# Normalised rows of two attentions made by ScalarE instead of VectorE

### Which function is being tuned?

```python
def _layer_norm(x, scale, offset):
    mu = jnp.mean(x, axis=-1, keepdims=True)
    var = jnp.var(x, axis=-1, keepdims=True)
    return (x - mu) * jax.lax.rsqrt(var + LN_EPS) * scale + offset

def _cross_attention(q_in, kv_in, wq, bq, wk, bk, wv, bv, wo, bo, bias_k, bias_v):
    ...
    logits = jnp.einsum('bqhk,bthk->bhqt', qh, kh) / scale
    weights = jax.nn.softmax(logits, axis=-1)
    ctx = jnp.einsum('bhqt,bthk->bqhk', weights, vh).reshape(b, q_len, H * K)
    return ctx @ wo + bo

def _forward(x, xf_1, xf_2, ...):
    res = x
    h = _layer_norm(x, ln1_scale, ln1_offset)
    x = res + _cross_attention(h, xf_1, ...)
    res = x
    h = _layer_norm(x, ln2_scale, ln2_offset)
    x = res + _cross_attention(h, xf_2, ...)
    h = _layer_norm(x, ln_mlp_scale, ln_mlp_offset)
    h = jax.nn.gelu(h @ w_fc1 + b_fc1, approximate=False) @ w_fc2 + b_fc2
    return x + h
```

### Which lines change?

ScalarE makes xn as x * rstd + shift. GpSimd makes shift = (-mean) * rstd with two more operations on 128x1, and VectorE's wait for TensorE and its operation for xn are gone from the attentions. On ScalarE the new operation stands after the exponential of a tile and ahead of the copies of its pT. The MLP's layer norm is unchanged.

```diff
@@ gpsimd
+            pool.memset(minus[:], -1.0).then_inc(fills, 1)
...
+            def rstd_and_shift(n):
+
+                m = ln_of1(n)
+                pool.wait_ge(ln_mv, m + 1)
+                pool.tensor_tensor(ve[:], mv[:, 1:2], eps1[:], ALU.add).then_inc(ln_eps, 1)
+                pool.tensor_tensor(minus_mean[:], mv[:, 0:1], minus[:], ALU.mult).then_inc(ln_eps, 1)
+                pool.wait_ge(ln_eps, TILES + 2 * (n - 1))
+                pool.tensor_tensor(rstd[:], ve[:], expo[:], ALU.pow).then_inc(ln_rstd, 1)
+                pool.wait_ge(ln_rstd, m + 1)
+                pool.tensor_tensor(shift[:], minus_mean[:], rstd[:], ALU.mult).then_inc(ln_shift, 1)
...
-                rstd_of(ln_of1(n), eps1[:])
+                rstd_and_shift(n)
                 x_plus_bias(n - 2, 0)
...
@@ scalar
+            def normal1(n, p, i):
+
+                act.wait_ge(hT_mm, n - 1)
+                act.wait_ge(ln_shift, n - 1)
+                nc.scalar.activation(xn[p][:], X[:, bass.ds(i, 1), :].rearrange("p a d -> p (a d)"), ACT.Identity,
+                                     bias=shift[:], scale=rstd[:]).then_inc(ln_done, 1)
...
                             exp1(n + p)
                         if last and p == 0 and layer + 1 == LAYERS:
                             hTm_copies(0)
+                        if not last or layer + 1 < LAYERS:
+                            normal1(n + p + 2, p, p if last else 2 * b + p + 2)
                         pT_copies(n + p)
                         if not last:
                             hT_copies(n + p + 2, p, layer)
...
@@ vector
                         if first and p == 0:
                             first_tile(layer)
-                            dve.wait_ge(hT_mm, n + 1)
-                            ln_normal(xn[0][:], tile_of(2), ln_of1(n + 2))
                             continue
...
-                        if not mlp:
-                            dve.wait_ge(hT_mm, n + 1)
-                            ln_normal(xn[p][:], tile_of(ahead), ln_of1(n + 2))
                         if mlp or not (last and p == 1):
                             weights(n)
```

More of the change, by code:

```diff
@@ L52 @@
 SCALE0, SCALE1 = HD ** -0.5, K ** -0.5
-N_FILLS = 8
+N_FILLS = 9
 WARM_UPS = 12
@@ L103, in build @@
         rstd = sb("rstd", [P, 1])
+        minus, minus_mean, shift = (sb(n, [P, 1]) for n in ("minus", "minus_mean", "shift"))
         stats4, mv4 = sb("stats4", [P, HALF, 6]), sb("mv4", [P, HALF, 2])
@@ L239, in build @@
             sem(n) for n in ("ln_stats", "ln_mv", "ln_eps", "ln_rstd", "ln_done"))
+        ln_shift = sem("ln_shift")
         bqs_done, kT0_mm, kT0_out, v0_mm, v0_out, q0_mm, q0_out, kblk_done = (
@@ L338, in _ @@
             pool.memset(eps1[:], EPS1).then_inc(fills, 1)
+            pool.memset(minus[:], -1.0).then_inc(fills, 1)
             pool.memset(vblk[:], 0.0).then_inc(fills, 1)
             pool.memset(sx[:, :, S2:KEYS], 0.0).then_inc(fills, 1)
-            pool.wait_ge(fills, 6)
+            pool.wait_ge(fills, 7)
             pool.memset(vblk[0:S2, :, :, 2 * HD:2 * HD + 1], 1.0).then_inc(fills, 1)
-            pool.wait_ge(fills, 7)
+            pool.wait_ge(fills, 8)
             pool.memset(vblk[S2:P, :, :, 2 * HD + 1:2 * HD + 2], 1.0).then_inc(fills, 1)
@@ L459, in _ @@
             for n in range(2, 4):
-                rstd_of(ln_of1(n), eps1[:])
+                rstd_and_shift(n)
                 x_plus_bias(n - 2, 0)
-            rstd_of(ln_of1(4), eps1[:])
+            rstd_and_shift(4)
             x_plus_bias(2, 0)
             with pool.Fori(5, TILES + 2) as n:
-                rstd_of(ln_of1(n), eps1[:])
+                rstd_and_shift(n)
                 x_plus_bias(n - 2, 0)
@@ L691, in attention, with pair @@
             def attention(layer):
-                def pair(n, first=False, last=False):
+                def pair(n, b, first=False, last=False):
                     for p in range(2):
@@ L720, in attention @@
                     oT0_copy(TILES - 1)
-                pair(n0, first=True)
+                pair(n0, 0, first=True)
                 with act.Fori(1, B - 1) as b:
-                    pair(b * 2 + n0)
-                pair(n0 + TILES - 2, last=True)
+                    pair(b * 2 + n0, b)
+                pair(n0 + TILES - 2, B - 1, last=True)
             attention(0)
```

### Where does the old version spend its time?

The page is one execution under the profiler, slowest core; times in us unless marked ns, Lnnn a source line. Parts: engine busy times, 40 slices in busy tenths (PEclk is TensorE's granted clock), DMA queues, the critical chain, the costliest instruction groups (busy, mean ns, idle before and its releaser), DMA issues.

```text
span 409.9 us, 6251 instructions
## 1 busy us (share of the span) xinstructions
PE 385.1 (94%) x2052; PEld 292.1 (71%) x2052; DVE 274.3 (67%) x428; ACT 190.0 (46%) x347; POOL 97.0 (24%) x162
## 2 busy tenths in 40 slices
PE   7999999999999898799999999999869899999997
PEld 6667667767676655566678888886536565689987
DVE  0685966968769468879994322325988989857361
ACT  1466666467556632322443556554434234556130
POOL 1030505325133404211111000000253322724100
PEclk8999999999999999899999999999989999999999
DMA  7922023032130220000000445370000000000101
GB/s 256 365 45 82 26 79 104 2 102 59 43 103 18 95 95 1 0 2 0 0 0 2 114 142 153 109 303 0 0 0 2 1 0 0 0 2 2 51 2 51
DMA packets 13061, 24.72 MB, mean 60 GB/s; under 512 B 5744, under 2 KB 7920, under 8 KB 12656
## 3 DMA queue, kind: packets, MB, share of 16 engines
q1 hardware_dynamic: 11952, 24.12, 18.1%
q10 hardware_dynamic: 1088, 0.31, 0.4%
HBM read 23.38 MB, written 1.05 MB: 60 GB/s over the span
## 4 chain that ended last, share of the span: by engine, by line
PE 77%; DVE 9%; ACT 5%; issue 4%; POOL 2%; DMA 2%; ACTq 0%; DVEq 0%; POOLq 0%
PE bank L1166 30%; PE s_banks L1166 27%; PE bank L1450 3%; PE s_banks L1231 3%; DMA hcols<-in_heads_dram 2%; PE s_banks L1171 2%; PE bank L1172 2%; PE bank L1173 2%; PE bank L1171 2%; PE s_banks L1173 2%; PE s_banks L1172 2%; DVE pxm L999 2%; DVE mx L983 1%; DVE sm L990 1%; DVE sx L979 1%
## 5 line engine op out<-in xcount | busy, mean ns | idle before, releaser
L1166 PE MATMUL bank<-VW,pT 128*128 128x256 f32 (+1 forms) x256 | 61.6, 394 | 2.8 <-ACT pT L668 2.2
L1166 PE MATMUL s_banks<-AC,hT 128*128 128x512 f32 (+1 forms) x128 | 57.6, 593 | 0.4 <-DVE sx L1015 0.4
L1166 PEld LDWEIGHTS bank<-VW,pT 128*128 128x128 f32 x256 | 48.9, 197 | 12.3 <-issue 3.2
L904 DVE COPY VW<-bank 64x512 f32 (+1 forms) x32 | 21.8, 682 | 44.5 <-PE bank L1166 44.3
L668 ACT COPY pT<-bank 128x512 f32<-128x512 f32 x32 | 17.6, 588 | 68.6 <-PE bank L1450 68.6
L1166 PEld LDWEIGHTS s_banks<-AC,hT 128*128 128x128 f32 x128 | 24.1, 190 | 24.4 <-issue 23.8
L366 POOL TENSOR_TENSOR ve<-mv,eps 128x1 f32<-128x1 f32 x22 | 4.2, 193 | 149.7 <-DVE mv L791 149.7
L1166 PE MATMUL bank<-ring,vT 128*128 128x256 f32 x128 | 34.3, 390 | 2.7 <-ACT AC L565 2.7
L1166 PE MATMUL s_banks<-ctxT,ring 128*128 128x256 f32 x128 | 32.5, 379 | 0.0
L840 DVE TENSOR_TENSOR scores_sb<-s_banks,mask 128x1024 f32<-128x1024 f32 x16 | 19.5, 1217 | 18.9 <-PE s_banks L1166 18.8
L1166 PE MATMUL bank<-ctxT,ring 128*128 128x256 f32 x128 | 30.5, 381 | 0.0
(11 more groups left out here) (144 smaller groups left out, 795.9 us busy)
## 6 DMA issues: line engine op xcount, KB each, us to landing
ring<-in_heads_dram SPq DMA_DIRECT2D x32, 512.0 KB, 3.5
fc<-in_fc_dram SPq DMA_DIRECT2D x2, 1024.0 KB, 6.1
X<-in_x_tok_dram SPq DMA_DIRECT2D x1, 1024.0 KB, 10.8
out_dram<-X SPq DMA_DIRECT2D x8, 128.0 KB, 1.9
xT<-in_xT_dram SPq DMA_DIRECT2D x1, 768.0 KB, 12.3
w<-in_w_dram SPq DMA_DIRECT2D x1, 640.0 KB, 5.5
rows<-in_rows_dram SPq DMA_DIRECT2D x4, 128.0 KB, 10.2
ctxT<-in_ctxT_dram SPq DMA_DIRECT2D x1, 256.0 KB, 2.8
```

The lines of the kernel that those rows point to most:

```text
L904: nc.vector.tensor_copy(VW[rows_to, 0::2, hp, :].rearrange("p b a d -> p b (a d)"), vw_ps(layer, w)[0:S2]).then_inc(vw_even_out, 1)
L1166: return nc.tensor.matmul(out, lhsT, rhs, start=(k == 0), stop=(k == n - 1), **kw)
```

### How fast was the old version?

| | |
|---|---|
| time, median of 3 runs | 411.73 us (411.49 to 413.86) |
| time of the profiled execution | 411.64 us |
| its span | 409.9 us |
| TensorE matmuls busy | 385.1 us (94%) |
| VectorE busy | 274.3 us (67%) |
| ScalarE busy | 190.0 us (46%) |
| GpSimd busy | 97.0 us (24%) |
| GpSimd, one operation on 128x1 (L366) | 193 ns mean |
| VectorE, one xn of 128x256 (L796), 14 of them | 325 / 329 / 2079 ns least, median, most |
| ScalarE, one copy of pT of 128x512 (L668) | 588 ns mean |
| pT turned by TensorE (L1450), matmul 128x128 | 286 ns mean |
| first cross attention, about | 145 to 200 us of the span |
| second cross attention, about | 284 to 345 us of the span |

### What happened to the run time?

Run time went up by 0.92%.

| | before | changed |
|---|---|---|
| median | 411.57 us (9 runs, 410.31 to 413.86) | 415.17 us (9 runs, 414.61 to 416.86) |
| ratio, 95% interval | | 1.0092 [1.0066, 1.0118] |
| the profiled execution, its span | 411.64 us, 409.9 us | 414.71 us, 412.9 us |

What follows compares the result with a forecast made beforehand. The prediction took TensorE to bound the first attention's steady tiles, with each attention's first tile deciding. It summed 411.7 + 1.5 (first attention's late copy) - 0.2 (end of the second) = 413.0 us, range 411.0 to 415.2.

Steps and rivals of the forecast that it cites:

- how late the copy comes: First tile of each attention: first copy of pT starts over 4 us late in the first, some 2 us in the second.
- the steady tiles gain nothing: First attention's steady tiles: TensorE is the bound; taking 0.33 us of xn from VectorE only lengthens its 1.59 us wait: gain 0.
- +1.5 us in the first attention: First attention's first tile: what remains of the late copy after TensorE's idle time and other waits hide part of it.
- 4.3 less 2.06 less 0.5: First attention: copy moves from 155.42 to near 159.7; 2.06 us of TensorE's idle time and about 0.5 us of other waits hide part.
- put at 0, as TensorE was idle for 3.92 us: Second attention's first tile: copy some 2 us late, covered by TensorE's 3.92 us of idle time before the next transposes: 0.
- The offsetting gain that was forecast: Second attention, tiles 2 and 3: GpSimd's split starts 0.4 us later; a gain elsewhere of as much offsets it: 0.
- The 0.2 us forecast for the end of the attention: End of the second attention, where VectorE sets the pace: gives back some 0.2 us.
- The strongest way to the other side: Second attention, tiles 2 and 3: VectorE reaches its weights before GpSimd's late split, gaining about 1.4 us each, for 410.3 us.

### Why the prediction missed

The forecast was 413.0 us, slower by 0.3%, and 415.2 us was measured, at the upper end of the range and with the right sign, but with a loss of 3.6 us where 1.3 was forecast.

**The main cause.** In the first tile of each attention ScalarE now waits for GpSimd's shift before it copies pT (the transposed softmax weights) out of PSUM, and everything of TensorE stands behind that copy. TensorE stands still, and its clock falls to the lower level for the matmuls behind. With one such wait put into the kernel before, and nothing else of the change, it took 415.5 us against 411.4. With the whole change kept and only those two operations swapped, it took 405.5 us against 411.6. The moved work is not the cause; its place in the list is. With the late copy kept and TensorE's gap filled with spare matmuls, so that the clock stayed up, the kernel took 410.8 us against 411.5: without the fall of the clock the change costs nothing in the median, late copy and all.

**Right: how late the copy comes.** The forecast had the first copy over 4 us late in the first attention and some 2 us late in the second. Measured from TensorE's turn (its transposing of the weights) just ahead of it, the copy came 5.08 us after instead of 0.64, so 4.4 us late, and in the second attention 2.2 us late. One term was small: xn on ScalarE was put at 0.45 us by comparison with a copy, and took 0.60. The Trainium skill has it nearer in "ScalarE: Activation LUTs", section "What ACT_TABLE_LOAD costs": 186 ns, 0.833 ns for each element and some 93 ns for each operand that points to a column of 128x1, which makes an estimate of 0.585 us with scale and bias; the trace agrees (0.60 us).

**Right in the outcome, for a wrong reason: the steady tiles gain nothing.** The forecast took a wait of VectorE of 1.59 us for that of a steady tile, and expected the change to lengthen it. That wait belongs to the one tile behind the old fall of the clock (177.39 us). In a steady tile VectorE waited 0.33 us for TensorE before and 0.35 after, and without xn its stretch from scores to weights was shorter by only 0.03 us (6.59 and 6.56 us). A steady tile took 8.3 us before and after.

**The step that failed: the sum had no term for TensorE's clock.** The forecast counted the late copy less TensorE's idle time, and put the rest at +1.5 us in the first attention (its own terms, 4.3 less 2.06 less 0.5, leave 1.7). With the gap filled with spare matmuls, the turn of the second tile came 14.08 us after the attention's first one, against 12.69 before: 1.39 us, so the waiting alone was sized well. In the changed kernel's trace it was 15.49, 1.41 us more, the values behind the gap taking 3.42 us instead of 1.99. In an execution of the changed kernel with only its new fill moved to a later place it was 16.28. Set beside the one with filled gaps, whose opening also ran at the full clock, that execution shows what the lower clock cost: 2.2 us in the first attention and 1.4 us in the second.

The +1.42 us that the first attention shows up to its fourth tile in the changed kernel's trace looks like the +1.5 forecast by accident. The kernel before had a gap of its own in front of the second tile's turn (2.06 us) and lost 1.39 us of clock behind it (9.72 us from there to the next tile, 8.33 in the changed kernel). The changed kernel does not have that gap, and this return, for which the forecast had no term either, hides in the sum what the new gap costs.

**Also missed: the second attention.** It was put at 0, as TensorE was idle for 3.92 us there before its next turns. Up to its fifth tile it cost 0.5 us in the changed kernel's trace and 1.0 with the fill moved. With the gap filled it took 41.37 us, 0.4 less than before: the wait was covered, and the clock was not. GpSimd's two added operations made its split of the MLP weights start later, as forecast, and VectorE's weights had to wait for it: the steps to the third and fourth tiles were 10.08 and 9.91 us instead of 9.89 and 9.73. The offsetting gain that was forecast came in the second tile: with the gap filled its turn came 0.8 us earlier than before, and in the changed kernel the clock took that away. The 0.2 us forecast for the end of the attention came as 0.1.

**Also missed: what the late copy kept the kernel from.** No term stood for the gain of a free VectorE, which before waited 1.45 us for rstd in the first tile and then made xn ahead of the next tile's scores. With the copy put first, the first attention up to its fourth tile took 27.64 us instead of 30.75 and the second up to its fifth 39.17 instead of 41.76, 5.7 us together; 1.4 of these are the lower clock that the old gap had left behind it. The strongest way to the other side that was named (VectorE gets to its weights ahead of GpSimd's split) did not happen in the third and fourth tiles of the second attention, for which it was named: in the third the split started at 313.28 and VectorE's reciprocal only ended at 313.65. It did happen in the second tile: VectorE's weights took 3.35 us beside the split before, and 1.23 us ahead of it in the changed kernel. There the late copy used the gain up; with the copy first that tile's turn came 3.0 us earlier than before.

**What stays open.** The two profiled executions are 3.0 us apart, the medians 3.6. Of the 3.0 us, 2.0 lie in the attentions. The rest lies in the opening, the stretch ahead of the first attention's first turn (1.15 us), where TensorE ran at the lower clock from 14.0 us on in the changed kernel's execution (granted 0.72 from 14 to 20 us) and not in the other (1.00; that one had lost a little earlier, 0.88 over the first 14 us). The new fill and the moved tiles are ruled out as its cause: alone in the kernel before they gave 411.8 us against 411.6, and the changed kernel with the fill moved took 415.0. Opening times of 155.9 to 156.1 us and of 154.2 to 154.8 were both seen, in kernels with and without the change. With a long opening on both sides (the kernel before with the fill alone, and the changed kernel) the attentions of the changed kernel cost 1.5 us; with a short one on both sides (the kernel before, and the changed kernel with the fill moved) 3.2 us. How these add up to 3.6 us in the median is not shown, as only one execution of each kernel leaves a trace, and nor is whether the changed kernel meets the longer opening more often. But the loss is there in the best executions too: the fastest of 59 of the kernel before took 409.6 us, the fastest of 20 of the changed kernel 413.1 (with the fill moved; 414.6 with it in its place).

### What carries over to other kernels?

When work moves to another engine, its place in that engine's in-order list matters more than its duration: find what it waits for, and put it behind everything that is ready earlier and that TensorE needs. Cost a new gap of TensorE twice, once as waiting time and once as matmuls at the lower clock behind it, and look also for the old gaps that vanish. If an expected gain is absent, try another order in the list before giving up the idea: here the swap of two operations was worth 9.6 us.

### What did the runs show of the hardware?

- Filling a gap of TensorE with matmuls that nobody needs gave 4.4 us in the median (415.2 to 410.8 us), 2.3 or 3.6 of them shown by the traces to come from the two gaps, by the execution that it is set beside. Overfilled by 2.5 us and 0.9 us, the same idea gave nothing (415.3 us).
- Times of one kernel come in steps that mostly go with the mean granted clock of the execution: in one session the kernel before took 409.7 us at 0.996, 411.4 at 0.992 and 413.3 at 0.988, and the kernel with the copy first 405.5 us at 1.000 and 407.3 at 0.992, though at 0.996 it took both 405.5 and 407.3. A step of some 1.8 us is near to what one fall of the clock cost in the traces (1.4 us in the first attention, and 1.8 us between an opening of 155.93 us and one of 154.17). The mean clock alone does not rank two kernels: both profiled executions had 0.988, 3 us apart.
- The clock fell behind an idle time of TensorE of 2.06 us too: the grant was 0.72 from 168 to 174 us of the kernel before, and the step to the next tile took 9.72 us instead of 8.33.
- Taking an operation off an engine can save less than its duration: without its xn of 0.33 us, VectorE's stretch from scores to weights in a steady tile was 0.03 us shorter.
- Xn on ScalarE took 0.60 us (128x256, scale and bias from columns), on VectorE 0.33 us undisturbed and up to 2.08 us while GpSimd worked.
